# A recommender tower with three cross layers on one core: the layout of its rows in DRAM, and the order of its loads

## The chip, the cores and the metric

The kernel runs on one core of one Trainium2 chip. The metric is device time in microseconds; lower is better. One execution was also recorded by the hardware profiler, and all times inside the kernel are counted from the start of that execution's span.

## The reference, cut to what matters

512 samples look up one row of 16 numbers in each of 32 tables. Three cross layers follow, in float32, then a small network of three matrix products.

```python
def cin(x0, Ws, bs):                       # x0: 512 x 32 fields x 16
    h, xs = x0, []
    for i in range(3):
        z = (x0[:, :, None, :] * h[:, None, :, :]).reshape(B, F * G, E)
        y = relu(einsum('oc,bce->boe', Ws[i], z) + bs[i][None, :, None])   # 128 channels
        if i != 2: x_keep, h = y[:, :64], y[:, 64:]
        else:      x_keep, h = y, y
        xs.append(x_keep)
    return jnp.sum(jnp.concatenate(xs, axis=1), axis=2)
h = jnp.concatenate([cin(e, ...), dense_ctx], axis=1)
h = relu(h @ W_top1 + b_top1); h = relu(h @ W_top2 + b_top2); y = h @ W_top3
```

Layer 0 crosses 32 x 32 fields, layers 1 and 2 cross 32 fields with 64 channels.

## The kernel before, in words

The batch is cut into 16 chunks of 32 samples; a chunk is 512 columns (32 samples by 16 numbers). The products z of a layer are formed as tiles of 128 rows by 512 columns. A tile of layers 1 and 2 is the 64 channels of h, twice, times a tile of x_rot that holds the 32 fields in a shifted order; 16 such tiles cover 32 x 64 pairs. x_rot has three slots, a chunk each. Two tiles are a group, so a layer has eight groups (g from 0 to 7).

There are three kinds of group (KINDS, "SPSDSSDP" and "SPDSPSDS"). For P, VectorE (DVE) makes the product in float32 and TensorE (PE) multiplies it in float32. For S, VectorE makes it into `rough`, ScalarE (ACT) rounds it to `high_S`, and GpSimd (POOL) subtracts to get `low_S`; TensorE takes three products of the parts. For D the subtraction is VectorE's. Each layer has four S, two D and two P groups.

Layer 0 takes products of x_rot with `x_still`, copied by ScalarE to PSUM as `x_near` (`bring_near`, L607). It uses four full tiles and a fifth product of 32 partitions only (L471 on VectorE, L692 on TensorE).

Work goes in 17 steps (s from 0 to 16). Step s does layer 1 of chunk s (called layer index 0 in the code: `make(s, k, edge, 0, g)`), then layer 0 of chunk s+1, then layer 2 of chunk s-1 (index 1). GpSimd's order in a step is: `number_rows` (L387), four low_S of index 0, then one chunk's eight lookups (`look_up`, L393, indirect DMAs from the tables into `emb`), then four low_S of index 1. Chunks 0, 1 and 2 are looked up ahead of the steps, chunk 3 in step 0, none in step 1, and chunk s+2 in steps 2 to 13. The number of rows for a chunk waits for the store of the chunk that had its slot.

SyncE issues all other transfers, in order. For each chunk it waits for the lookups, stores `emb` three times into DRAM (`scratch`, three copies of 32 rows of 2 KB, one DMA each, L299), waits for `s_store`, then loads `x_still` (L322, or L333 for chunk 0) and the 16 tiles in 32 DMAs of 128 KB (L315: two tiles, 32 partitions each), in two parts, tiles 0 to 5 and the rest. A part waits until layer 2 of the chunk that had the slot has been made. In the start (chunk 0) only two copies are stored ahead of the first loads, and the third behind tiles 0 to 7. For chunks 1 and 2 the order is: store, wait, x_still (after PE's layer 0 of the chunk ahead), tiles.

ScalarE's order matters for the start. In step 1 it rounds the first three groups, then calls `bring_near(2)`, which waits for x_still and for the first part of the tiles of chunk 2, and only then (n == 3) hands on h of chunk 0's layer 1 and rounds the remaining groups:

```python
if edge == 1 and n == 3:
    act.wait_ge(s_used[0], NG)
    hand_on(0, 1, True)
    keep(0, 1, True)
round_high(s, edge, 0, g)
if n == (len(groups) - 1 if edge == 0 else NEAR_AFTER) and ...:
    bring_near(s + 1, i + (k + 1) // SLOTS, (k + 1) % SLOTS)
```

TensorE starts with eight passes that only keep it busy (`keep_warm`, L737), released by the first store.

Of the kernel before, what the change touches and what calls it, by code (L numbers as in the profile page):

```python
# [36 lines left out]
P = 128  # L37
B, F, E = 512, 32, 16
O = 128
# [9 lines left out]
S0 = [0, 8, 1, 9]  # L49
T = F * G // P  # L50
T0 = 4
TD, QD = 4, 1
REPS = 3
# [23 lines left out]
SLOTS = 3  # L77
STEPS = CHUNKS + 1
LAST_STEP = STEPS - 1
assert (STEPS - 5) % SLOTS == 0  # L80
# [3 lines left out]
assert max(S0) + 2 * (PART_0 - 1) + F <= 2 * F  # L84
# [56 lines left out]
def dlrm_tower(nc, ids, tables, dense, w0a, w0b, w0d, w_plain, w_split, cin_bias,  # L141
               top1, top1d, top2, bias2, top3, scratch, out):
    with ExitStack() as ctx:
# [19 lines left out]
        w0_sb = sb("w0_sb", [P, T0, O])  # L163
        w0d_sb = sb("w0d_sb", [P, O])
# [11 lines left out]
        w0t_sb = before_x[:, 0:T0 * O].rearrange("p (t o) -> p t o", o=O)  # L176
        w_stage = before_x[:, T0 * O:T0 * O + len(SPLIT) * GT * O]
# [26 lines left out]
        s_store3 = sem("s_store3")  # L204
# [33 lines left out]
        def over_steps(eng, step):  # L238

            for s in range(2):  # L240
                step(s, 0, s, s)
            with eng.Fori(0, (STEPS - 5) // SLOTS) as j:
                for s in range(2, 2 + SLOTS):
                    step(j * SLOTS + s, j + s // SLOTS, s % SLOTS, None)
            for s in range(STEPS - 3, STEPS):
                step(s, s // SLOTS, s % SLOTS, s)
# [9 lines left out]
        SHIFT16 = slice(F * QD, F * QD + F)  # L256

        def pieces(t0, t1):

            return -(-(t1 - t0) // GT)  # L260

        def loads(i, k):


            return 16 * ((Q * pieces(0, PART) + 1) * (i + 1)
                         - (k == 0) * (Q * (pieces(0, PART) - pieces(T0 + 1, PART_0)) + 1))

        def late_loads(i, k):

            return 16 * Q * (pieces(PART, T) * (i + 1) - (k == 0) * (pieces(PART, T) - pieces(PART_0, T)))  # L270

        def stored(c):

            return 16 * (REPS * (c + 1) - 1)

        def still(c):

            v = scratch[c, 0:F, :]
            return bass.AP(v.tensor, v.offset, [[0, Q], [C, F], [1, C]])

        def windows(c, row, tiles):

            v = scratch[c, row:row + F, :]
            return bass.AP(v.tensor, v.offset, [[C, F], [2 * C, tiles], [1, C]])

        @block.sync
        def _(sp):
# [3 lines left out]
            sp.dma_start(w0d_sb[SHIFT16, :], w0d).then_inc(s_w0, 16)  # L291
# [3 lines left out]

            def store(c, k, reps=range(REPS), done=s_store):

                for rep in reps:
                    sp.dma_start(scratch[c, F * rep:F * rep + F, :].rearrange("r (q n) -> q r n", q=Q),  # L299
                                 emb[:, k, :, :].rearrange("p j e -> p (j e)")).then_inc(done, 16)  # L300

            def store_all(c, i, k):

                sp.wait_ge(s_gather[k], 16 * JC * (i + 1))
                store(c, k)
# [3 lines left out]
            def load(c, k, t0, t1, done):  # L309


                for t in range(t0, t1, GT):
                    for q in (0, 2, 1, 3):
                        n = min(GT, t1 - t)
                        sp.dma_start(x_rot[F * q:F * q + F, k, t:t + n, :],  # L315
                                     windows(c, S0[q] + 2 * t, n)).then_inc(done, 16)

            def fetch(c, i, k, part, prior):

                t0, t1 = ((0, PART), (PART, T))[part]  # L320
                if part == 0:
                    sp.dma_start(x_still[:, :], still(c)).then_inc(s_x[k][0], 16)  # L322
                if prior:

                    sp.wait_ge(s_made[1], made(c - SLOTS, 1, t1 // GT - 1))
                load(c, k, t0, t1, s_x[k][part])


            sp.wait_ge(s_gather[0], 16 * JC)
            store(0, 0, range(2))  # L330
# [552 lines left out]
```

## Time and profile before

| | us |
|---|---|
| median of 3 runs (551.37 to 552.82) | 551.6 |
| the profiled execution, whole | 551.59 |
| its span, on which the rows lie | 549.8 |
| TensorE busy (matmul) | 503.2 |
| VectorE busy | 440.8 |
| GpSimd busy | 429.1 |
| ScalarE busy | 288.5 |
| moved by DMA | 79.54 MB, 145 GB/s on average |

Busy is time inside instructions; the idle time in front of an instruction is charged to what released it. An engine whose share is below 100% can still set the pace of a stretch, if what lies between its instructions is its own issue time. SPq is SyncE's queue: its times are those of issuing a DMA, not of the transfer.

### The profile page before, as it was taken

What the parts mean: (1) busy time and instruction counts of PE and PEld (TensorE: products, weight loads), DVE (VectorE), ACT (ScalarE), POOL (GpSimd) and SP (SyncE); (2) the same over time, 40 slices, a digit from 0 to 9 for tenths busy, and PEclk for the clock granted to TensorE, in tenths of its full rate; (3) what the DMA queues carried; (4) which work ended last, traced back from release to release, by engine and by line L of the source; (5) the groups of instructions that cost most, each with busy time, mean ns of one, the idle gap of its engine ahead of it and who ended that gap; (6) DMA issues with size and microseconds to landing.
All of it is one profiled execution on the core that took longest, in us unless ns stands there. A gap on an engine that the chain in (4) does not pass through costs nothing.

```text
span 549.8 us, 6737 instructions
## 1 busy us (share of the span) xinstructions
PE 503.2 (92%) x1674; PEld 315.3 (57%) x1674; DVE 440.8 (80%) x407; ACT 288.5 (52%) x329; POOL 429.1 (78%) x276
## 2 busy tenths in 40 slices
PE   0486849999999999999999999999999999999997
PEld 0134425666657575757575656566666657574666
DVE  0255457999899979998999999998989898984650
ACT  2033153747484837575665647474747483834531
POOL 6877343889898999989898989898989896752550
PEclk9987787999999999999999999999999999999996
DMA  6579591574939292939585776758493939200000
GB/s 201 126 214 258 139 261 35 130 216 82 251 79 263 55 260 66 261 78 219 124 200 136 170 167 168 175 137 206 109 234 80 255 75 261 92 4 0 1 0 0
DMA packets 55621, 79.54 MB, mean 145 GB/s; under 512 B 11123, under 2 KB 19987, under 8 KB 55478
## 3 DMA queue, kind: packets, MB, share of 16 engines
q1 hardware_dynamic: 51510, 78.31, 56.7%
q0 software_dynamic: 4096, 1.06, 1.8%
q8 instruction: 6, 0.10, 0.1%
q14 instruction: 9, 0.07, 0.0%
HBM read 76.18 MB, written 3.15 MB: 144 GB/s over the span
## 4 chain that ended last, share of the span: by engine, by line
POOL 41%; PE 21%; issue 20%; DMA 9%; SPq 8%; ACT 1%; POOLq 0%; DVE 0%
POOL low_S L403 24%; POOL emb L393 16%; SPq L315 6%; DMA scratch<-emb 5%; DMA emb<-in_tables,rows_sb 3%; PE y L716 2%; PE y L726 2%; PE side L716 2%; PE y L728 2%; PE y L727 2%; PE side L789 2%; SPq L299 2%; PE side L726 1%; PE side L728 1%; PE side L727 1%
## 5 line engine op out<-in xcount | busy, mean ns | idle before, releaser
L403 POOL TENSOR_TENSOR low_S<-rough,high_S 128x1024 fp32r<-128x1024 f32 x128 | 302.7, 2394 | 63.3 <-ACT high_S L599 63.1
L599 ACT ACTIVATE high_S<-rough 128x1024 fp32r<-128x1024 f32 x128 | 134.3, 1056 | 42.6 <-DVE rough L486 39.5
L393 POOL DMA_INDIRECT emb<-in_tables,rows_sb x128 | 123.9, 968 | 37.0 <-issue 36.0
L494 DVE TENSOR_TENSOR low_D<-rough_d,high_D 128x1024 fp32r<-128x1024 f32 x64 | 78.3, 1223 | 29.9 <-ACT high_D L599 29.4
L486 DVE TENSOR_TENSOR rough<-x_rot,side 128x1024 f32<-128x1024 f32 x64 | 77.7, 1213 | 13.6 <-ACT side L568 11.0
L599 ACT ACTIVATE high_D<-rough_d 128x1024 fp32r<-128x1024 f32 x64 | 65.8, 1028 | 32.7 <-PE side L728 23.2
L486 DVE TENSOR_TENSOR rough<-x_rot,h 128x1024 f32<-128x1024 f32 x64 | 77.8, 1215 | 1.7 <-ACT h L568 1.3
L688 PE MATMUL side<-prod,w_sb 128*128 128x512 f32 x128 | 62.0, 629 | 6.8 <-DVE prod L465 6.8
L726 PE MATMUL side<-high_S,w_high 128*128 128x512 f32 x120 | 59.8, 498 | 7.7 <-POOL low_S L403 7.7
L716 PE MATMUL y<-prod,wp_sb 128*128 128x512 f32 x136 | 65.7, 605 | 0.3 <-DVE prod L486 0.3
L568 ACT ACTIVATE kept<-side,cb_sb 64x512 f32<-64x512 f32 x31 | 21.2, 683 | 79.9 <-PE side L728 79.5
L726 PE MATMUL y<-high_S,w_high 128*128 128x512 f32 x136 | 55.7, 410 | 6.8 <-POOL low_S L403 6.8
L716 PE MATMUL side<-prod,wp_sb 128*128 128x512 f32 x120 | 58.0, 607 | 0.0
L727 PE MATMUL y<-low_S,w_high 128*128 128x512 f32 x136 | 53.7, 395 | 0.0
L728 PE MATMUL y<-high_S,w_low 128*128 128x512 f32 x136 | 53.6, 394 | 0.0
L728 PE MATMUL side<-high_S,w_low 128*128 128x512 f32 x120 | 47.5, 396 | 0.0
L727 PE MATMUL side<-low_S,w_high 128*128 128x512 f32 x120 | 47.3, 394 | 0.0
L688 PEld LDWEIGHTS side<-prod,w_sb 128*128 128x128 f32 x128 | 25.5, 202 | 35.2 <-issue 28.6
L726 PE MATMUL y<-high_D,w_high 128*128 128x512 f32 x68 | 40.2, 591 | 3.2 <-DVE low_D L494 3.2
L716 PEld LDWEIGHTS y<-prod,wp_sb 128*128 128x128 f32 x136 | 24.2, 189 | 31.8 <-issue 29.8
L465 DVE TENSOR_TENSOR prod<-x_rot,side 128x1024 f32<-128x1024 f32 x30 | 35.2, 1215 | 7.4 <-ACT side L607 7.4
L486 DVE TENSOR_TENSOR prod<-x_rot,h 128x1024 f32<-128x1024 f32 x32 | 38.8, 1213 | 1.8 <-PE side L716 1.8
(66 smaller groups left out, 683.1 us busy)
## 6 DMA issues: line engine op xcount, KB each, us to landing
x_rot<-scratch SPq DMA_DIRECT2D x508, 128.0 KB, 5.1
x_still<-scratch SPq DMA_DIRECT2D x16, 256.0 KB
scratch<-emb SPq DMA_DIRECT2D x48, 64.0 KB
emb<-in_tables,rows_sb POOLq DMA_INDIRECT x128
x_rot<-in_w_split SPq DMA_DIRECT2D x1, 1536.0 KB, 9.0
x_rot<-in_top SPq DMA_DIRECT2D x2, 512.0 KB
wp_sb<-in_w_plain SPq DMA_DIRECT2D x1, 512.0 KB, 9.7
x_rot<-scratch SPq DMA_DIRECT2D x8, 64.0 KB, 5.0
```

The lines of the kernel that those rows point to most:

```text
L315: sp.dma_start(x_rot[F * q:F * q + F, k, t:t + n, :], windows(c, S0[q] + 2 * t, n)).then_inc(done, 16)
L393: nc.gpsimd.indirect_dma_start(out=emb[:, k, j, :], out_offset=None, in_=tables, in_offset=bass.IndirectOffsetOnAxis(ap=rows_sb[:, k, j:j ...
L403: nc.gpsimd.tensor_tensor(low["S"][:, at, :, :], rough[:, slot("rough S", layer, g), :, :], high["S"][:, at, :, :].bitcast(F32), ALU.subtr ...
L465: nc.vector.tensor_tensor(prod[:, slot("P", -1, g), :, :], x_rot[:, k, GT * g:GT * g + GT, :], twice(near), ALU.mult).then_inc(s_made0, 1)
L486: nc.vector.tensor_tensor(dst, x_rot[:, (k - layer) % SLOTS, GT * g:GT * g + GT, :], twice(h[layer][:, :]), ALU.mult).then_inc(s_made[laye ...
L494: nc.vector.tensor_tensor(low["D"][:, at, :, :], rough_d[:, :, :], high["D"][:, at, :, :].bitcast(F32), ALU.subtract).then_inc(s_low["D"][ ...
L599: nc.scalar.activation(high[kind][:, slot(f"parts {kind}", layer, g), :, :], src, ACT.Copy).then_inc(s_high[layer], 1)
L688: mm = nc.tensor.matmul(y[0][:, :], w0_sb[:, GT * g + t, :], prod[:, slot("P", -1, g), t, :], start=g == 0 and t == 0, stop=False)
L716: mm = nc.tensor.matmul(total, wp_sb[:, OF["P"].index((l, g)), t, :], prod[:, slot("P", l, g), t, :], start=start and t == 0, stop=stop an ...
L726: nc.tensor.matmul(total, w_hi, hi, start=start and t == 0, stop=False)
L727: nc.tensor.matmul(total, w_hi, lo, start=False, stop=False)
L728: mm = nc.tensor.matmul(total, w_lo, hi, start=False, stop=stop and t == GT - 1)
```

## The change

Rows of a chunk in DRAM: 9 half blocks of 16 rows, in the order 0, 1, 1, 0, 1, 0, 0, 1, 0 of the two halves of the fields, 144 rows in place of 96. Tile t is then rows t to t+127: partition p holds row p+t, so that any number of tiles in sequence is one contiguous run for each partition, and one DMA over 128 partitions loads them. A chunk is loaded in two DMAs (tiles 0 to 5, 6 to 15) and x_still in four of 64 KB (its quarters start at rows 0, 39, 0, 40). It is stored in three DMAs: three half-block pairs by one DMA of 128 partitions with three copies, two copies of the first half by 64 partitions, one of the second by 64 partitions.

Lookups: step s looks up chunk s+3, for s from 0 to 12, in the slot that the step leaves free. Layer 0: the fifth tile is a full one of 128 partitions, on VectorE and TensorE; the weights of pairs that occur twice are zero.

```diff
-S0 = [0, 8, 1, 9]
+HALF = F // 2
+BLOCKS = [0, 1, 1, 0, 1, 0, 0, 1, 0]
+ROWS = HALF * len(BLOCKS)
+STILL = [0, 39, 0, 40]
...
+            def store(c, i, k):
+
+                sp.wait_ge(s_gather[k], 16 * JC * (i + 1))
+                rows = emb[:, k, :, :].rearrange("p (a j) e -> p a (j e)", a=1)
+                for part, first, times in ((slice(0, P), 0, 3), (slice(0, G), 5, 2), (slice(G, P), 2, 1)):
+                    n = part.stop - part.start
+                    sp.dma_start(blocks(c, first, 3, times, n),
+                                 rows[part, :, :].to_broadcast([n, times, JC * E])).then_inc(s_store, 16)
+
+            def load_still(c, done):
+
+                for q in range(Q):
+                    sp.dma_start(x_still[F * q:F * q + F, :], scratch[c, STILL[q]:STILL[q] + F, :]).then_inc(done, 16)
+
+            def load(c, k, t0, t1, done):
+
+                sp.dma_start(x_rot[:, k, t0:t1, :].rearrange("p t n -> p (t n)"),
+                             windows(c, t0, t1 - t0)).then_inc(done, 16)
+
+            def fetch(c, k):
+
                 sp.wait_ge(s_store, stored(c))
...
+                sp.wait_ge(s_made[1], made(c - SLOTS, 1, PART // GT - 1))
+                load(c, k, 0, PART, s_x[k][0])
+
+                sp.wait_ge(s_used[-1], NG0 * c)
+                load_still(c, s_x[k][0])
+                sp.wait_ge(s_made[1], made(c - SLOTS, 1, NG - 1))
+                load(c, k, PART, T, s_x[k][1])
+
+
+            store(0, 0, 0)
 
             sp.wait_ge(s_store, stored(0))
-            sp.dma_start(x_still[:, :], still(0)).then_inc(s_start[0], 16)
             load(0, 0, 0, GT, s_start[0])
+            load_still(0, s_start[0])
             load(0, 0, GT, T0 + 1, s_start[1])
             load(0, 0, T0 + 1, PART_0, s_x[0][0])
-            store(0, 0, range(2, REPS), s_store3)
...
             load(0, 0, PART_0, T, s_x[0][1])
 
+            store(1, 0, 1)
+
             sp.wait_ge(s_store, stored(1))
+            load(1, 1, 0, PART, s_x[1][0])
 
             sp.wait_ge(s_used[-1], NG0)
-            fetch(1, 0, 1, 0, False)
-            fetch(1, 0, 1, 1, False)
-            store_all(2, 0, 2)
+            load_still(1, s_x[1][0])
+            load(1, 1, PART, T, s_x[1][1])
+            store(2, 0, 2)
+
+            sp.wait_ge(s_store, stored(2))
+            load(2, 2, 0, PART, s_x[2][0])
+
+            sp.wait_ge(s_wlow, 1)
+            load(2, 2, PART, T, s_x[2][1])
+
             sp.wait_ge(s_used[-1], NG0 * 2)
...
+            load_still(2, s_x[2][0])
+            store(3, 1, 0)
+            with sp.Fori(1, (CHUNKS - 1) // SLOTS) as i:
                 for k in range(SLOTS):
...
+                    fetch(i * SLOTS + k, k)
+                    store(i * SLOTS + k + 1, i + (k + 1) // SLOTS, (k + 1) % SLOTS)
...
             def step(s, i, k, edge):
 
-                ahead = 3 if edge == 0 else 2 if edge is None else 0
-                k2 = (k + ahead) % SLOTS
+                c, ahead = s + SLOTS, edge is None or edge + SLOTS < CHUNKS
                 if ahead:
-                    number_rows(s + ahead, k2)
+                    number_rows(c, k)
...
-                nc.vector.tensor_tensor(x_still[SHIFT16, :], x_rot[SHIFT16, k, TD, :], near[SHIFT16, :],
-                                        ALU.mult).then_inc(s_made0, 1)
+                nc.vector.tensor_tensor(x_still[:, :], x_rot[:, k, T0, :], near, ALU.mult).then_inc(s_made0, 1)
...
-                nc.tensor.matmul(y[0][:, :], w0d_sb[SHIFT16, :], x_still[SHIFT16, :],
+                nc.tensor.matmul(y[0][:, :], w0_sb[:, T0, :], x_still[:, :],
                                  start=False, stop=True).then_inc(s_used[-1], 1)
...
-            pe.wait_ge(s_store, 16 * 2)
+            pe.wait_ge(s_store, stored(0))
```

## Rows read from the trace of the kernel before

**Rows 1.** The page: busy time of each engine, its share and instruction count

```profile
PE 503.2 (92%) x1674; PEld 315.3 (57%) x1674; DVE 440.8 (80%) x407; ACT 288.5 (52%) x329; POOL 429.1 (78%) x276
```

**Rows 2.** Waits from 115 to 448 us: total, times, longest

```profile
POOL emb L393 <- issue: 27.3, 95, 0.3
...
ACT side L607 <- DMA x_rot<-scratch: 6.8, 7, 1.6
...
PE y L726 <- POOL low_S L403: 6.4, 12, 0.6
```

**Rows 3.** Timeline of POOL, steps 1 to 3: start, length, form, idle before

```profile
80.70 4.69 POOL L403 TENSOR_TENSOR low_S<-rough,high_S 128x1024 fp32r<-128x1024 f32 x2 [8.17 <-ACT high_S L599]
94.06 4.69 POOL L403 TENSOR_TENSOR low_S<-rough,high_S 128x1024 fp32r<-128x1024 f32 x2 [8.67 <-ACT high_S L599]
99.78 4.76 POOL L403 TENSOR_TENSOR low_S<-rough,high_S 128x1024 fp32r<-128x1024 f32 x2 [1.03 <-ACT high_S L599]
...
115.22 0.96 POOL L393 DMA_INDIRECT emb<-in_tables,rows_sb  x1
116.48 0.94 POOL L393 DMA_INDIRECT emb<-in_tables,rows_sb  x1 [0.31 <-issue]
...
124.92 9.45 POOL L403 TENSOR_TENSOR low_S<-rough,high_S 128x1024 fp32r<-128x1024 f32 x4
```

**Rows 4.** The chain that ended last: first lookup of step 13 (start, length)

```profile
433.27 0.96 POOL emb L393
```

**Rows 5.** Timeline of POOL behind its last lookup

```profile
442.98 18.88 POOL L403 TENSOR_TENSOR low_S<-rough,high_S 128x1024 fp32r<-128x1024 f32 x8
```

**Rows 6.** Timeline of PE, steps 13 and 14, around layer 0

```profile
442.48 1.98 PE L716 MATMUL y<-prod,wp_sb 128*128 128x512 f32 x4
...
446.84 0.39 PE L728 MATMUL y<-high_S,w_low 128*128 128x512 f32 x1
447.79 0.50 PE L726 MATMUL y<-high_S,w_high 128*128 128x512 f32 x1 [0.56 <-POOL low_S L403]
...
466.82 3.60 PE L688 MATMUL side<-prod,w_sb 128*128 128x512 f32 x8
470.35 1.12 PE L692 MATMUL side<-x_still,w0d_sb 32*128 32x512 f32 x2
471.40 1.98 PE L716 MATMUL y<-prod,wp_sb 128*128 128x512 f32 x4
```

**Rows 7.** Timeline of ACT in the start

```profile
54.51 0.60 ACT L607 ACTIVATE side<-x_still 128x512 f32<-128x512 f32 x1 [4.55 <-DMA x_rot<-scratch]
...
70.06 1.03 ACT L599 ACTIVATE high_D<-rough_d 128x1024 fp32r<-128x1024 f32 x1
76.99 0.60 ACT L607 ACTIVATE side<-x_still 128x512 f32<-128x512 f32 x1 [5.90 <-DMA x_rot<-scratch]
```

**Rows 8.** Timeline of SyncE's queue in the start: times of issue

```profile
14.48 1.31 SPq L299 DMA_DIRECT2D scratch<-emb  x2
18.40 0.61 SPq L333 DMA_DIRECT2D x_still<-scratch  x1
...
28.57 4.04 SPq L299 DMA_DIRECT2D scratch<-emb  x4
...
65.09 16.01 SPq L315 DMA_DIRECT2D x_rot<-scratch  x32
```

**Rows 9.** DMA from 70 to 82 us: x_rot loads of chunk 2

```profile
DMA packets 1922, 3.17 MB, mean 264 GB/s; under 512 B 383, under 2 KB 383, under 8 KB 1921
```

**Rows 10.** DMA from 6 to 10 us: the load of the weights w_split

```profile
DMA packets 241, 1.46 MB, mean 365 GB/s; under 512 B 43, under 2 KB 74, under 8 KB 148
...
q1 hardware_dynamic: 181, 1.45, 92.7%
```

**Rows 11.** DMA from 26 to 36 us: rate in 40 slices; stores from the eighteenth slice on

```profile
GB/s 215 316 240 301 287 283 326 236 221 273 242 305 223 301 217 264 254 125 90 86 94 119 84 86 84 84 86 88 84 88 107 92 115 137 326 322 340 242 254 238
```

**Rows 12.** Timeline of DVE in step 0: its wait for tiles 8 to 15

```profile
43.56 1.22 DVE L486 TENSOR_TENSOR rough<-x_rot,side 128x1024 f32<-128x1024 f32 x1 [2.66 <-DMA x_rot<-scratch]
```

More of the change, by code:

```diff
@@ L48 @@
 CHUNKS = B // BC
-S0 = [0, 8, 1, 9]
 T = F * G // P
 T0 = 4
-TD, QD = 4, 1
-REPS = 3
+HALF = F // 2
+BLOCKS = [0, 1, 1, 0, 1, 0, 0, 1, 0]
+ROWS = HALF * len(BLOCKS)
+FIELD = [HALF * BLOCKS[row // HALF] + row % HALF for row in range(ROWS)]
+assert all({*FIELD[p:p + T], *FIELD[p + G:p + G + T]} == {*range(F)} for p in range(G))
+STILL = [0, 39, 0, 40]
 GT = 2
@@ L241, in over_steps @@
                 step(s, 0, s, s)
-            with eng.Fori(0, (STEPS - 5) // SLOTS) as j:
+            with eng.Fori(0, (STEPS - 8) // SLOTS) as j:
                 for s in range(2, 2 + SLOTS):
                     step(j * SLOTS + s, j + s // SLOTS, s % SLOTS, None)
-            for s in range(STEPS - 3, STEPS):
+            for s in range(STEPS - 6, STEPS):
                 step(s, s // SLOTS, s % SLOTS, s)
@@ L255, in dlrm_tower, with blocks @@
         HAND = [slice(G, P), slice(0, G)]
-        SHIFT16 = slice(F * QD, F * QD + F)
-        def pieces(t0, t1):
-            return -(-(t1 - t0) // GT)
         def loads(i, k):
[L265 to L270, printed above, removed]
+            return 16 * ((Q + 1) * (i + 1) - Q * (k == 0))
         def stored(c):
[L274 to L279, printed above, removed]
+            return 16 * STORES * (c + 1)
         def windows(c, row, tiles):
-            v = scratch[c, row:row + F, :]
-            return bass.AP(v.tensor, v.offset, [[C, F], [2 * C, tiles], [1, C]])
+            v = scratch[c, row:row + 1, :]
+            return bass.AP(v.tensor, v.offset, [[C, P], [1, tiles * C]])
+        def blocks(c, first, apart, times, parts):
+            v = scratch[c, HALF * first:HALF * first + 1, :]
+            return bass.AP(v.tensor, v.offset, [[C // Q, parts], [HALF * apart * C, times], [1, C // Q]])
         @block.sync
@@ L309, in load @@
[L309 to L326, printed above, removed]
@@ L363, in _ @@
-            for c in range(CHUNKS // SLOTS * SLOTS, CHUNKS):
-                sp.wait_ge(s_used[-1], NG0 * c)
-                store_all(c, c // SLOTS, c % SLOTS)
-                fetch(c, c // SLOTS, c % SLOTS, 0, True)
-                fetch(c, c // SLOTS, c % SLOTS, 1, True)
+                    fetch(i * SLOTS + k, k)
+                    store(i * SLOTS + k + 1, i + (k + 1) // SLOTS, (k + 1) % SLOTS)
+            for c in range((CHUNKS - 1) // SLOTS * SLOTS, CHUNKS):
+                fetch(c, c % SLOTS)
+                if c + 1 < CHUNKS:
+                    store(c + 1, (c + 1) // SLOTS, (c + 1) % SLOTS)
@@ L435, in _ @@
         def _(dve):
[L437 to L440 removed]
+            dve.wait_ge(s_w0, 32)
+            nc.vector.tensor_tensor(w0_sb[:, :, :], w0_sb[:, :, :], w0t_sb[:, :, :], ALU.add).then_inc(s_w0ready, 1)
             dve.wait_ge(s_whigh, 1)
@@ L458, in layer0 @@
                     if first:
-                        dve.wait_ge(s_start[g], 16 * (Q * pieces(GT, T0 + 1) if g else Q + 1))
+                        dve.wait_ge(s_start[g], 16 * (1 if g else Q + 1))
                     last = last_user("P", c - 1, edge, -1, g)
```

76 lines of the change are left out of this document (27 added, 49 removed).

## The prediction, as it was made before the changed kernel ran

> **What bounds the kernel now.** I read the page first [rows 1]: TensorE is busy 92% of the span and GpSimd 78%, which points at TensorE. The waits of the steady stretch say otherwise [rows 2]. There GpSimd's only idle time is "issue", 95 times 0.3 us between its lookups, while TensorE waits for GpSimd's low_S once in each of 12 steps. GpSimd's timeline makes it plain [rows 3]: the lookups start at 115.22 and the first low_S behind them at 124.92, 9.7 us; eight low_S at 2.36 us are 18.9; numbering the rows some 0.2. That sums to 28.9 us, and a step lasts (433.27 - 115.22) / 11 = 28.91 us [rows 3, 4]. So GpSimd is full, with its issue time counted, in every step that has lookups, steps 2 to 13. Behind its last lookup (442.98, [rows 5]) TensorE sets the pace.
>
> The start is set by something else: data. In step 1 ScalarE is ready for `bring_near(2)` at 71.1 and waits until 76.99 for chunk 2's x_still and first tiles [rows 7]. Its queue holds the hand-on of chunk 0 behind that, so GpSimd's next low_S comes at 80.70 (8.2 us idle) [rows 3]. I call the end of this wait t; it is 77.0 now. From there to the first lookup of step 2 it is 115.22 - 76.99 = 38.2 us.
>
> The span before is then t + 38.2 + 11 steps of 28.91 (318.0) + lookups 9.7 + tail 106.8 (549.8 - 442.98) = 549.7, against 549.8 measured [rows 3, 5].
>
> **Lookups moved to step 1.** The change takes no lookup away; it moves the twelve bound steps from 2 to 13 to 1 to 12. Step 1 gets 9.7 us of lookups. GpSimd ends its third and fourth low_S at 85.4 = t + 8.4 and is idle 8.67 us to 94.06 [rows 3]. The lookups end at t + 18.1, 1.0 us late for that instruction; the two low_S there end at t + 22.8, where the next one starts anyway (99.78 = t + 22.8). Cost 0.1 us; if the cover were gone, it would be 9.7 (the bounds). Step 13 loses its lookups and becomes TensorE's. TensorE's own step is 471.40 - 442.48 = 28.9, less the hole between 447.07 (the start 446.84 plus 0.23) and 447.79, 0.7: 28.2 [rows 6].
>
> **Fifth full tile.** Layer 0 takes 471.40 - 466.82 = 4.58 us on TensorE, of which the 32-partition product 1.05 [rows 6]. A full tile goes as the other four, 3.53 / 4 = 0.88, so 0.2 to 0.3 us less; I take 0.3. Bounds 0 and 0.5. In the bound steps it only makes TensorE's wait longer. It counts in steps 13 and 14. On VectorE the product keeps its 512 columns, so I cost the extra partitions at nothing.
>
> **The tail and the steady stretch.** Span = t + 38.3 + 10 x 28.91 (289.1) + 9.7 + 27.9 (step 13 without lookups) + 106.8 - 0.3 = t + 471.5. With t unchanged this is 548.5: the steady part of the change is worth only 1.2 us. The 27 fewer DMAs per chunk save some 13 us of SyncE's issue time (0.5 us each, [rows 8]), but they hide now: ScalarE waits for loads only 6.8 us in seven waits of the stretch [rows 2], off GpSimd's path. The new waits of `fetch` stand in SyncE's queue with the load of tiles 6 to 15 and the next chunk's store behind them; all of these are released a step ahead of their use. GpSimd's row numbering waits for the store of chunk s in step s, a store issued in step s-1 or earlier, so I cost it at nothing; were it late, GpSimd itself would stand.
>
> **The rate of the loads.** So all hangs on t. Three chunks must come from DRAM before it, each 16 x 0.262 + 0.262 = 4.46 MB. The old loads run at 264 GB/s; of 1922 packets 1539 carry 2 KB and 383 are the short ones that end a DMA on each engine [rows 9]. SyncE issues 32 DMAs in 16.0 us [rows 8], which is 262 GB/s too, so issue and engines are matched. In the new form a partition's run is 12 or 20 KB, and there are six DMAs in place of 33. The nearest row is the load of w_split, 12 KB runs: 365 GB/s, at 92.7% of the engines' time, so 390 at full [rows 10]. The tile rows are read from a small region that overlaps between partitions, which w_split is not. Bounds: 264 (nothing gained, as the region is the limit) and 390. I take 360, nearer the 12 KB row, because run length is what changes.
>
> The Trainium skill ("DMA: Bandwidth & Descriptors", Bandwidth) measures 341 GB/s for one DMA of 1 MB and 138 for one of 64 KB, and advises batches of 1 MB and more. By its 341 the three chunks would take 2 us more than by 360. The trace agrees in direction: 365 against 264.
>
> **The stores.** They grow from 0.197 to 0.295 MB per chunk, all 512-byte pieces. Stores move at about 87 GB/s even when the engines have nothing else [rows 11], so 3.4 us per chunk; chunk 0's first store had 0.131 MB and took 14.48 to 18.40 [rows 8]. With 0.164 MB more: 18.40 + 1.9 = 20.3 us. This is a loss of 1.9 us at once. From all of this the start runs like this, with 1.25 us from issue to first data (18.40 to about 19.65) and data in the order of issue:
>
> - chunk 0: data 21.5 to 33.9 (4.46 / 0.36 = 12.4). The first two tiles and x_still (0.79 MB) are there by about 24.5, not 27.1.
> - store of chunk 1 behind it: 37.3, seen at 37.7; chunk 1: 39.0 to 51.4. Its x_still is there at 45, when ScalarE comes for it; it now waits until 54.51 [rows 7].
> - store of chunk 2: 54.8, seen 55.2; chunk 2: 56.4 to 68.8.
> - x_still of chunk 2 is now issued last, behind both loads of tiles: landed at t = 69.6.
>
> In short t = 32.5 + 13.4 / rate (MB and MB/us). The other thing that could hold t is ScalarE itself. It is ready at 71.1 now. The waits for data in step 0 that fall away are 4.55 us (L607) [rows 7] and 2.66 on VectorE [rows 12], layer 0 of chunk 1 may run in fewer gaps,, and the first store costs 1.9: 71.1 - 4.6 - 2.7 + 1.9 = 65.7, and 62 if those gaps go. Data is later, so data decides.
>
> Order of landing: the Trainium skill ("DMA: Bandwidth & Descriptors", Queues, rings and completion order) says that each DMA engine consumes its ring in order, while completion is not first in, first out. The trace agrees with the first: four stores issued from 28.57 drain only once the loads ahead are through, at about 30.3 [rows 8, 11].
>
> **Sum.** 69.6 + 471.5 = 541.1 us of span. The profiled execution took 551.59 against its span of 549.8 and the median of 551.6, so 1.8 is added: **542.9 us**, 8.7 less than before (1.6%).
>
> **Rivals.**
> 1. *The start's queue is no faster (the other side).* Place: x_still of chunk 2 at the end of SyncE's queue, behind three chunks and larger stores. At 264 GB/s t = 83.3 and the time is 556.6, 0.9% slower. For it: the old loads fill their engines (264 GB/s as a mean over 12 us), from the same sort of region, and x_still was at the head of its chunk and is now at its tail. Against: the 365 of 12 KB runs. It decides below 13.4 / (78.3 - 32.5) = 0.293: under 293 GB/s the change costs time; 0.3% slower (553.3) is reached at 282, 0.3% faster (549.9) at 304.
> 2. *Data is in time.* If x_still does not have to stand behind all tiles, or loads reach 390 and stores overlap them, t is ScalarE's own 62 to 65.7: 62 + 471.5 + 1.8 = 535.3, up to 539.0.
> 3. *The lookups in step 1 are not hidden.* If VectorE and ScalarE come sooner after t than they do now, low_S of layer 2 queues behind the lookups; up to 9.7 us of loss, 552.6 at full rate. Against: TensorE's work between t and t + 17 is the same.
> 4. *TensorE is the bound in the steady steps.* Then the full tile takes 0.3 us from each of 12 steps, 3.6 in all: 539.3. Against: GpSimd has no idle time but issue [rows 2, 3].
>
> **Chances.** Forecast (325 GB/s, a tenth under my value, to 390: 540.2 to 547.0) 0.50. A rate between 282 and 325: 0.17, of which 0.10 faster (547.0 to 549.9) and 0.07 within 0.3%. Rival 1 below 282 GB/s, up to 556.6 at 264: 0.14. Rival 2: 0.10. Rival 3: 0.07, of which 0.02 faster, 0.02 same, 0.03 slower. Rival 4: 0.02. Faster by over 0.3% (what a measurement can tell from nothing): 0.50 + 0.10 + 0.10 + 0.02 + 0.02 = 0.74; same 0.09; slower 0.17. The likeliest case has its own range, 540.2 to 547.0. For 8 in 10 I go down to rival 2, 535.5, and up to 555, most of the way to rival 1.
>
> **What would show it.** In the changed profile: loads at 330 to 390 GB/s with packets above 8 KB; the first store seen at 20.3; L607 of step 1 starting near 69.6 behind a DMA; lookups of step 1 some 8.5 us behind it, those of step 2 near 108; steps of 28.9 from step 2 to 12 with lookups; one of about 28 behind. Wrong would make it: a rate under 304; steady steps of another length than 28.9, as from longer low_S or lookups; or a step 1 and 2 in which TensorE takes longer than now behind t.

## The result and the profile after

The changed kernel takes 534.07 us (median of 4 runs, 533.09 to 535.31), the kernel before, on the same chip, 552.07 us (551.37 to 552.82). The ratio is 0.9675, 95% interval 0.9647 to 0.9703. That is 18.0 us less, where 8.7 were forecast, and 1.4 us under the low end of the predicted range. The profiled execution took 533.41 us around a span of 531.6.

On a second chip the changed kernel took 534.09 us, in a form whose trace shows no difference (`store_four`, below), and the kernel before took 547.13 (546.09 to 553.05); the ratio there is 0.9774 [0.9713, 0.9834]. So the new kernel repeats, and the old one differs between the chips by 4.9 us. Of that, 3.2 us can be the clock of the tail, shown below; the rest stays open.

The page answers to [rows 1] with the same picture. The waits from 102 to 395 us answer to [rows 2]. Their columns are the total, the times and the longest.

```profile
PE 488.4 (92%) x1674; PEld 311.5 (59%) x1674; DVE 437.2 (82%) x405; ACT 288.3 (54%) x329; POOL 429.3 (81%) x276
```

```profile
POOL emb L381 <- issue: 24.0, 84, 0.3
...
PE y L709 <- POOL low_S L391: 6.9, 10, 0.7
```

GpSimd again has no idle time but its own issue, and TensorE waits once a step for low_S, now in 10 steps. ScalarE's waits for loads, 6.8 us in [rows 2], are gone from the list. They were off GpSimd's path.

GpSimd's timeline answers to [rows 3 to 5]. Its columns are start, length, form, and idle time before with what ended it.

```profile
68.25 4.70 POOL L391 TENSOR_TENSOR low_S<-rough,high_S 128x1024 fp32r<-128x1024 f32 x2 [7.34 <-ACT high_S L582]
73.09 0.96 POOL L381 DMA_INDIRECT emb<-in_tables,rows_sb  x1
...
82.80 9.45 POOL L391 TENSOR_TENSOR low_S<-rough,high_S 128x1024 fp32r<-128x1024 f32 x4
...
101.97 0.95 POOL L381 DMA_INDIRECT emb<-in_tables,rows_sb  x1 [0.16 <-issue]
...
391.00 0.96 POOL L381 DMA_INDIRECT emb<-in_tables,rows_sb  x1 [0.16 <-issue]
...
400.72 18.88 POOL L391 TENSOR_TENSOR low_S<-rough,high_S 128x1024 fp32r<-128x1024 f32 x8
```

The lookups of step 1 now run from 73.09, and eight low_S follow without a gap. Steps 2 to 12 start from 101.97 to 391.00: ten intervals of 28.90 us. The last lookups end at 400.72, 130.9 us before the end.

ScalarE's timeline of the start answers to [rows 7]. Its waits for the data of chunks 1 and 2 were 4.55 and 5.90 us.

```profile
44.90 0.60 ACT L590 ACTIVATE side<-x_still 128x512 f32<-128x512 f32 x1
...
64.54 0.60 ACT L590 ACTIVATE side<-x_still 128x512 f32<-128x512 f32 x1 [5.47 <-DMA x_still<-scratch]
```

The first wait is gone and the second is still there: data decides t, which is now 64.54. SyncE's queue (times of issue) answers to [rows 8].

```profile
14.69 1.82 SPq L295 DMA_DIRECT2D scratch<-emb  x3
17.84 0.35 SPq L305 DMA_DIRECT2D x_rot<-scratch  x1
...
31.61 1.71 SPq L295 DMA_DIRECT2D scratch<-emb  x3
34.79 0.33 SPq L305 DMA_DIRECT2D x_rot<-scratch  x1
...
41.97 1.72 SPq L295 DMA_DIRECT2D scratch<-emb  x3
49.48 0.82 SPq L305 DMA_DIRECT2D x_rot<-scratch  x2
51.96 1.85 SPq L301 DMA_DIRECT2D x_still<-scratch  x4
```

L305 is the first load behind each store, so its start is when the store is seen: 17.84, 34.79 and 49.48 us. The transfers themselves are in the DMA view. The first group is from 53 to 59 us, the loads of chunk 2's tiles, and answers to [rows 9]; the second is from 30 to 36 us (rate in 40 slices), with chunk 1's three stores from the sixteenth slice to the twenty-eighth, and answers to [rows 11].

```profile
DMA packets 239, 2.57 MB, mean 428 GB/s; under 512 B 48, under 2 KB 91, under 8 KB 91
...
q1 hardware_dynamic: 164, 2.55, 101.3%
```

```profile
GB/s 451 451 556 225 130 31 127 151 17 11 14 10 0 0 0 31 34 243 352 341 287 79 113 205 168 7 62 140 17 0 0 0 41 10 3 0 0 0 573 737
```

The loads run at 428 GB/s where 264 were seen before and 360 predicted. The large store runs at 243 to 352 GB/s where stores ran at about 87.

Where the 18.2 us of span went, from these rows:

| | before | after | difference |
|---|---|---|---|
| span start to t | 76.99 | 64.54 | -12.45 |
| t to the first lookup of step 2 | 38.23 | 37.43 | -0.80 |
| bound steps behind it, at 28.90 | 11 (318.05) | 10 (289.03) | -29.0 |
| the last lookups | 9.71 | 9.72 | 0 |
| from there to the end | 106.82 | 130.88 | +24.1 |

The last row is a step at TensorE's pace more, 27.65 us (428.87 to 456.52 in TensorE's timeline below), less 0.3 from layer 0 and 3.3 at the end of the kernel. The 0.80 us of the second row need not be the change: in `before_store16` and `before_warm`, which keep the old lookups, the same stretch is 37.36 and 36.73 us.

### The profile page after: what moved, and what is told of

Same layout as the page of the kernel before. It is cut to its first block, busy times and chain, and to the rows that moved or that the text cites. A ratio compares the mean times of both kernels' runs of the same rounds, so it can differ in the third digit from the quotient of the medians.

```text
span 531.6 us, 5642 instructions
## 1 busy us (share of the span) xinstructions
PE 488.4 (92%) x1674; PEld 311.5 (59%) x1674; DVE 437.2 (82%) x405; ACT 288.3 (54%) x329; POOL 429.3 (81%) x276
## 4 chain that ended last, share of the span: by engine, by line
POOL 47%; PE 25%; issue 23%; DMA 2%; ACT 1%; DVE 0%; POOLq 0%; SPq 0%; DVEq 0%
POOL low_S L391 26%; POOL emb L381 21%; PE y L699 3%; PE y L709 3%; PE y L711 3%; PE y L710 3%; DMA x_still<-scratch 2%; PE side L671 2%; PE side L699 2%; PE side L709 2%; PE side L711 2%; PE side L710 2%; PE side L772 2%; PE side L739 1%; PE side L737 1%
## 5 line engine op out<-in xcount | busy, mean ns | idle before, releaser
L582 ACT ACTIVATE high_D<-rough_d 128x1024 fp32r<-128x1024 f32 x64 | 65.7, 1027 | 34.0 <-PE side L711 26.1
L699 PE MATMUL y<-prod,wp_sb 128*128 128x512 f32 x136 | 64.2, 594 | 0.5 <-DVE prod L469 0.5
L671 PE MATMUL side<-prod,w_sb 128*128 128x512 f32 x128 | 57.7, 593 | 1.0 <-DVE prod L449 1.0
L699 PE MATMUL side<-prod,wp_sb 128*128 128x512 f32 x120 | 56.4, 592 | 0.0
L709 PEld LDWEIGHTS y<-high_S,w_high 128*128 128x128 f32 x136 | 25.6, 188 | 28.5 <-POOL low_S L391 23.6
L699 PEld LDWEIGHTS y<-prod,wp_sb 128*128 128x128 f32 x136 | 25.5, 189 | 27.8 <-issue 26.6
L671 PEld LDWEIGHTS side<-prod,w_sb 128*128 128x128 f32 x128 | 24.0, 189 | 26.4 <-issue 23.8
```

The lines of the kernel that those rows point to most:

```text
L582: nc.scalar.activation(high[kind][:, slot(f"parts {kind}", layer, g), :, :], src, ACT.Copy).then_inc(s_high[layer], 1)
L671: mm = nc.tensor.matmul(y[0][:, :], w0_sb[:, GT * g + t, :], prod[:, slot("P", -1, g), t, :], start=g == 0 and t == 0, stop=False)
L699: mm = nc.tensor.matmul(total, wp_sb[:, OF["P"].index((l, g)), t, :], prod[:, slot("P", l, g), t, :], start=start and t == 0, stop=stop an ...
L709: nc.tensor.matmul(total, w_hi, hi, start=start and t == 0, stop=False)
```

## The experiments

The kernels run on the same chip as the kernel before; its median stands with each group. Two theories on the loads went in: that long pieces make them fast (mine), and that their number does. What they left over led to a third, the partitions that one load covers.

**How the loads are cut.** One function of the changed kernel is edited, with the counts that its semaphores wait for. All parts of the computation stay. The cut below is shortened and shows the six variants one under the other; each run has one of them. Before: 547.13 us for the first two, 548.85 for the next two, 548.26 for the last two.

```diff
-                sp.dma_start(x_rot[:, k, t0:t1, :]..., windows(c, t0, t1 - t0))
+                # one_tile: 128 partitions, one tile each
+                for t in range(t0, t1): sp.dma_start(x_rot[:, k, t:t + 1, :]..., windows(c, t, 1))
+                # small_loads: 32 partitions q, two tiles; quad_loads: four tiles
+                for t in range(t0, t1, 2 or 4):
+                    for q in range(Q): sp.dma_start(x_rot[F * q:F * q + F, k, t:t + n, :]..., ...)
+                # quarter_loads: 32 partitions, all tiles of a part
+                for q in range(Q): sp.dma_start(x_rot[F * q:F * q + F, k, t0:t1, :]..., ...)
+                # half_tiles: 128 partitions, half a tile
+                for t in range(t0, t1):
+                    for n in (0, C // 2): sp.dma_start(x_rot[:, k, t, n:n + C // 2], ...)
+                # half_parts: 64 partitions, all tiles of a part
+                for p in (0, G): sp.dma_start(x_rot[p:p + G, k, t0:t1, :]..., ...)
```

> The changed kernel, but each tile of x_rot is loaded by a DMA of its own over 128 partitions: 16 DMAs of 256 KB with runs of 2 KB per chunk, not two with runs of 12 and 20 KB. Theory A (long runs give the rate): loads fall from about 420 GB/s to between 264 and 320, three chunks take 3 to 5 us more each, 543 to 549. Theory C (few DMAs, not long runs, give the rate: the short closing packets are what is saved): 16 DMAs keep most of it, 535 to 539.

> The changed kernel, but the tiles are loaded in 32 DMAs of 128 KB per chunk (two tiles, 32 partitions), as before, with runs of 4 KB now. Theory A and C both expect the old pace of SyncE's issue and of the closing packets: near 265 GB/s at the most, three chunks 5 us slower each, 546 to 552. A rival that puts the gain on the order of the start and the stores alone expects 534 to 537.

> The changed kernel with tiles loaded in DMAs of four tiles by 32 partitions: 20 DMAs of 128 to 256 KB per chunk with runs of 4 to 8 KB. In the run with one tile per DMA (16 of 256 KB, runs of 2 KB) loads kept near 390 GB/s, in the one with 32 DMAs of 128 KB they fell to about 250. If the number of DMAs sets the rate: near 400 in stretches of 256 KB DMAs, 536 to 540 as a whole. If the spread over 128 partitions is what counts and 32 partitions are slow: near 260, 545 or more.

> The changed kernel with each load cut into four by partitions: 8 DMAs of 384 and 640 KB per chunk with runs of 12 and 20 KB. If the number of DMAs sets the rate: as the changed kernel, 534 to 536. If a DMA over 32 partitions is slower whatever its size: 540 or more.

> The changed kernel with each of its 16 loads of a chunk's tiles cut in two: 32 loads of 128 KB, each over all 128 partitions, in pieces of 1 KB. If the spread over the 128 partitions alone sets the rate, the rate is held only by SyncE's issue (128 KB each 0.45 to 0.6 us, 220 to 290 GB/s), ScalarE's wait for x_still ends at 72 to 80 us, and the time is 541 to 549 us. If the number of loads or the length of the pieces sets it, as in the kernel with 32 loads over 32 partitions (248 GB/s, wait over at 82.99, 552.7 us), the result is that one again or worse: 551 us or more. I expect the first, with the wait over near 76 and 545 us.

> The changed kernel with its loads of a chunk cut over 64 partitions each: 4 loads of 0.75 and 1.25 MB, in pieces of 12 and 20 KB. With 128 partitions such pieces moved at 410 to 420 GB/s, with 32 at 213. If the number of partitions of a load sets the rate in proportion to the partitions up to some bound, 64 move at 300 to 420 GB/s, ScalarE's wait for x_still ends at 64.5 to 72 us, and the time is 534 to 543 us. If anything under all 128 partitions is slow, it is 213 again: the wait ends near 90 and the time is 558 to 561 us. I expect the first, nearer to 540 us.

What the DMA view shows while chunk 2 is loaded: `one_tile`, `small_loads`, `quad_loads` and `half_tiles` from 53 to 59 us, `quarter_loads` and `half_parts` from 50 to 58. The q1 rows are packets, MB and the share of the 16 engines' time. In this order:

```profile
DMA packets 1253, 2.14 MB, mean 357 GB/s; under 512 B 173, under 2 KB 220, under 8 KB 1253
...
q1 hardware_dynamic: 1159, 2.12, 97.0%
```

```profile
DMA packets 668, 1.50 MB, mean 250 GB/s; under 512 B 244, under 2 KB 310, under 8 KB 668
...
q1 hardware_dynamic: 536, 1.47, 96.4%
```

```profile
DMA packets 362, 1.33 MB, mean 221 GB/s; under 512 B 142, under 2 KB 202, under 8 KB 206
...
q1 hardware_dynamic: 240, 1.29, 98.8%
```

```profile
DMA packets 1864, 1.46 MB, mean 244 GB/s; under 512 B 250, under 2 KB 1864, under 8 KB 1864
...
q1 hardware_dynamic: 1706, 1.42, 79.6%
```

```profile
DMA packets 368, 1.92 MB, mean 240 GB/s; under 512 B 128, under 2 KB 160, under 8 KB 288
...
q1 hardware_dynamic: 320, 1.90, 111.0%
```

```profile
DMA packets 348, 1.85 MB, mean 232 GB/s; under 512 B 113, under 2 KB 143, under 8 KB 271
...
q1 hardware_dynamic: 298, 1.84, 107.2%
```

The rate at full share is worked out from the q1 rows: MB, by the length of the window, by the share. A share above 100% cannot be exact. Over 16 us (70 to 86 us) the shares of `quarter_loads` and `half_parts` are 103.3 and 100.2%, and they move 3.46 and 3.37 MB: 216 and 211 GB/s without any division. The kernel before, from 70 to 82 us as in [rows 9], has 3.15 MB at 105.8%, which is 248 GB/s at full share:

```profile
q1 hardware_dynamic: 1921, 3.15, 105.8%
```

| | partitions of a load | loads of a chunk's tiles | pieces, KB | GB/s at full share | t, us | time, us | ratio |
|---|---|---|---|---|---|---|---|
| changed kernel | 128 | 2 | 12, 20 | 420 | 64.54 | 534.07 | 0.9675 |
| `one_tile` | 128 | 16 | 2 | 364 | 67.39 | 537.20 | 0.9812 [0.9762, 0.9862] |
| `half_tiles` | 128 | 32 | 1 | 297 | 80.46 | 549.94 | 1.0021 [0.9985, 1.0058] |
| `half_parts` | 64 | 4 | 12, 20 | 215 | 91.15 | 561.85 | 1.0224 [1.0145, 1.0302] |
| `small_loads` | 32 | 32 | 4 | 254 | 82.99 | 552.74 | 1.0088 [1.0044, 1.0132] |
| `quad_loads` | 32 | 20 | 4, 8 | 218 | 85.18 | 556.17 | 1.0149 [1.0087, 1.0212] |
| `quarter_loads` | 32 | 8 | 12, 20 | 214 | 89.75 | 560.65 | 1.0217 [1.0152, 1.0282] |

The table is read in pairs. `quarter_loads` and `half_parts` have the pieces of the changed kernel, full engines and half its rate. `one_tile` has the 2 KB pieces of the kernel before and 364 GB/s. So length is not what halves the rate, and neither is number: with 32 partitions, 8 loads are slower than 32, and 16 loads over 128 partitions lose only 3 us of t. `one_tile` had landed in the range of the theory of number (535 to 539); `quad_loads` and `quarter_loads` missed that theory's ranges by 16 and 25 us. `small_loads` also answers a rival that gives the gain to the stores and the order of the start alone: it expected 534 to 537, and 552.74 came. The partitions that one load covers set the rate, in two levels: all 128 give up to 420, and 64 give no more than 32, about 215.

I had expected 64 to lie between; that miss is what points at the cause. The Trainium skill ("SBUF — State Buffer", Door 1: The DMA port swizzle) says that a transfer's bandwidth depends on how many of 16 ports its partitions reach, that partitions 0 to 31 and 0 to 63 both reach the same eight, and gives 218 GB/s for eight and 436 for sixteen, as what large transfers approach. The trace agrees: 214 to 218 and 420. The 254 of `small_loads`, and the 248 of the kernel before, lie above that; that their many short loads overlap would explain it, but no run shows it. The Trainium skill ("SBUF — State Buffer", "Can I just issue two DMAs to hit both halves?") says that two loads, one to each half, do not add up; `half_parts` is that case, at 215. No run loads 64 partitions spread over both halves, so that ports decide, and not the plain number of partitions, rests on the Trainium skill and not on a run.

`half_tiles` is slow for another reason, and my expectation for it was 5 us low. Its engines are busy only 79.6% of the time. SyncE's queue shows why:

```profile
60.63 16.03 SPq L316 DMA_DIRECT2D x_rot<-scratch  x32
76.71 1.82 SPq L309 DMA_DIRECT2D x_still<-scratch  x4
```

32 loads take 16.03 us to issue, 0.50 us each, so 262 GB/s is the most that loads of 128 KB can reach from this queue. The kernel before had both limits at once: full engines at 248 GB/s, and 32 loads in 16.01 us [rows 8]. `half_tiles` lifts only the one of the engines and is no faster than it. That comparison is not clean, as x_still of chunk 2 stands last in its queue and stood first in the old one.

**The stores.** The kernel before gets the new order of partitions in `emb` (samples inside fields in place of fields inside samples) and a plain 128-partition pattern for its stores. Before: 549.39 us.

```diff
-                    sp.dma_start(scratch[c, F * rep:F * rep + F, :].rearrange("r (q n) -> q r n", q=Q),
+                    sp.dma_start(bass.AP(v.tensor, v.offset, [[C // Q, P], [1, C // Q]]),
```

> The kernel before with its three stores per chunk of 64 KB each, but in the new order of partitions, so that the DRAM side is 128 pieces in sequence and not 4 by 32. Theory A (the new order alone makes a store quick, 16 DMA engines for 4): a store of 64 KB moves at 300 GB/s or more in place of 87, the first loads are issued near 17.5 us and not at 18.4, and the kernel gains 0.5 to 1.5 us. Theory B (it was the larger number of bytes per DMA that did it): no change in the rate of the stores.

It took 546.88 us, ratio 0.9983 [0.9945, 1.0022], with t = 74.39. The interval holds no change at all, so the time neither shows nor refutes the gain of 0.5 to 1.5 us; the trace has to decide. The rates are those of 15 to 17 us in 40 slices, the two stores of chunk 0. The queue is below it.

```profile
GB/s 0 0 0 0 0 0 0 0 0 0 0 0 143 236 307 338 205 72 10 0 0 61 184 276 338 257 154 41 0 0 0 0 0 0 0 0 0 0 0 0
```

```profile
14.76 0.82 SPq L300 DMA_DIRECT2D scratch<-emb  x2
16.82 0.72 SPq L334 DMA_DIRECT2D x_still<-scratch  x1
```

Each of the two stores peaks at 338 GB/s. They are seen at 16.82 in place of 18.40 [rows 8], and t is 2.6 us earlier. In the kernel before, the stores at about 87 GB/s [rows 11] use a quarter of the engines' time; this is from 31 to 33 us:

```profile
DMA packets 306, 0.18 MB, mean 91 GB/s; under 512 B 48, under 2 KB 274, under 8 KB 306
...
q1 hardware_dynamic: 254, 0.17, 26.1%
```

The Trainium skill ("DMA: Bandwidth & Descriptors", Why a DMA increments its semaphore by 16 and not by 1) says that the slowest dimension of a transfer's patterns decides how many of the 16 engines share it, the largest number up to 16 that divides it. The old pattern's slowest dimension is 4, and 26.1% is about 4 engines of 16: the trace agrees. I also cut the new stores' DRAM pattern into 4 by 32:

```diff
-            return bass.AP(v.tensor, v.offset, [[C // Q, parts], [HALF * apart * C, times], [1, C // Q]])
+            return bass.AP(v.tensor, v.offset, [[parts // 4 * C // Q, 4], [C // Q, parts // 4],
+                                                [HALF * apart * C, times], [1, C // Q]])
```

> The changed kernel with the same stores, bytes and rows, but each written with a slowest dimension of 4 in place of 128 on the DRAM side, as the stores before had it. Theory A (the new store is quicker because it runs on 16 DMA engines and not on 4): a store drops to the old rate near 87 GB/s, the first one is seen at 20 us or later and not at 17.8, the three stores ahead of the wait for chunk 2 cost 2 us each, and the whole is 538 to 541. Theory B (the store is limited by the count of its DMAs or of its 512-byte pieces): unchanged, 534.

534.09 us against 547.13, with t = 64.05 and stores up to 353 GB/s: nothing changed in the trace. The edit probably came to the same pattern as before it, so this run says nothing on the rule. It stands as a second measurement of the changed kernel.

**The order at the end of the start's queue.** x_still of chunk 2 goes ahead of tiles 6 to 15:

```diff
             load(2, 2, 0, PART, s_x[2][0])
+            sp.wait_ge(s_used[-1], NG0 * 2)
+            load_still(2, s_x[2][0])
             sp.wait_ge(s_wlow, 1)
             load(2, 2, PART, T, s_x[2][1])
-            sp.wait_ge(s_used[-1], NG0 * 2)
-            load_still(2, s_x[2][0])
```

> The changed kernel with one move: for chunk 2 the four x_still loads are issued behind the first part of the tiles and ahead of tiles 6 to 15. Theory (data that stands behind all tiles of chunk 2 sets the end of ScalarE's wait in step 1, now 64.5 us): the wait of 5.5 us goes, ScalarE copies near 59 us, and the whole falls by 4 to 6 us to 528 to 530. Rival (the wait is filled by something equally late: low_S on GpSimd or tiles 6 to 15): no change, 533 to 535.

It took 529.69 us (529.21 to 529.75), against 547.13 a ratio of 0.9669 [0.9625, 0.9713]. That beats both kernels.

```profile
53.42 1.72 SPq L301 DMA_DIRECT2D x_still<-scratch  x4
55.19 0.42 SPq L305 DMA_DIRECT2D x_rot<-scratch  x1
```

```profile
60.56 0.60 ACT L590 ACTIVATE side<-x_still 128x512 f32<-128x512 f32 x1
```

There is no idle time before `bring_near(2)`: ScalarE itself decides now, at 60.56, and the first lookup of step 2 comes at 98.03, 37.5 us behind it. The tail of the queue was worth 4 us.

In the changed kernel the store of chunk 1 is issued at 31.61 only. Its last lookup ran on GpSimd from 25.11 to 26.41, and the bulk loads of chunk 0 stop at about 31; the lookups of this stretch take up to 6.6 us to land. This is that lookup in GpSimd's timeline:

```profile
25.11 1.30 POOL L381 DMA_INDIRECT emb<-in_tables,rows_sb  x1 [0.30 <-issue]
```

I tried to make this queue shorter, in `still_first`, by moving half of chunk 2's lookups behind step 0's first four low_S:

```diff
+                if edge == 0:
+                    look_up(2, range(JC // 2, JC))
```

> The kernel with x_still of chunk 2 ahead of tiles 6 to 15, and besides the last four lookups of chunk 2 made in step 0 behind the four low_S and not ahead of them. GpSimd's first low_S waits for its own lookups now (36.8 us, where high_S is there at 32.3). Theory (with data in time, GpSimd's lookups ahead of step 0 are the next bound of the start): low_S begins near 32.5, ScalarE copies chunk 2's x_still near 57 and not at 60.6, the whole is 526 to 528. Rival (the later gather delays chunk 2's store and tiles by as much): 529 to 532.

533.15 us against 548.85, 0.9702 [0.9657, 0.9746]. The store of chunk 2 moved from 42.33 to 50.17, and ScalarE waits 4.24 us for x_still again, with t = 61.41 for 60.56. The mechanism of the rival was right (a later gather, a later store), at 0.9 us of t; the median lies above its range too. Between the two profiled executions the spans differ by 4.0 us, and 3.2 of these are the low clock of the tail that is told of below, which this profile has and that of `still_first` has not. The medians are 3.5 us apart, and how many of the other executions had that clock is not shown.

**The lookups.** They were moved alone in the kernel before (549.39 us), and put back alone in the changed one.

```diff
-                ahead = 3 if edge == 0 else 2 if edge is None else 0
+                ahead = 3 if edge is None or edge + 3 < CHUNKS else 0
```

> The kernel before with the lookups alone moved: three chunks ahead, in steps 0 to 12 in place of 0 and 2 to 13. By the working of the prediction the time of ScalarE's wait in step 1 stays at 77 us, the lookups of step 1 hide in GpSimd's idle 8.7 us, and one bound step of 28.9 becomes one of 28.2: 1 to 2 us less than before. Rival (lookups in step 1 are not hidden): 2 to 9 us more.

> The changed kernel with the lookups where they were before (two chunks ahead in steps 2 to 13, none in step 1). If the move is worth only the one bound step and the idle time in step 1: 535 to 537. If loads in the start gain by lookups that are made sooner: more than 538.

`before_lookups` took 550.3 us, 0.9985 [0.9952, 1.0018]: no loss of 2 to 9 us, and a gain of 1 to 2 us is too small for this interval. Its GpSimd:

```profile
81.33 4.69 POOL L403 TENSOR_TENSOR low_S<-rough,high_S 128x1024 fp32r<-128x1024 f32 x2 [12.06 <-ACT high_S L598]
86.17 0.96 POOL L393 DMA_INDIRECT emb<-in_tables,rows_sb  x1 [0.15 <-issue]
...
95.88 9.44 POOL L403 TENSOR_TENSOR low_S<-rough,high_S 128x1024 fp32r<-128x1024 f32 x4
...
115.16 0.96 POOL L393 DMA_INDIRECT emb<-in_tables,rows_sb  x1 [0.15 <-issue]
```

Eight lookups more stand ahead of step 2, and its own start at 115.16 where they started at 115.22 [rows 3]. They are hidden. The two profiled executions both have the low clock in their tail, and their spans are 549.8 and 548.6 us, 1.2 less. `lookups_late` took 536.72 us, 0.9755 [0.9701, 0.981], with t = 64.19 and the first lookup of step 2 at 101.69, where the changed kernel has 64.54 and 101.97. Its tail clock was the low one, so 3.2 us of its profiled 535.4 are not from the lookups; what is left of the move is about 1 us, near the 1.2 predicted. That rests on one profile of each; the medians (536.72 and 534.07) come from different chips.

**The fifth product.** TensorE takes it from 32 of the 128 partitions (this leaves out the products of the other 96). Before: 549.39 us.

```diff
-                nc.tensor.matmul(y[0][:, :], w0_sb[:, T0, :], x_still[:, :],
+                nc.tensor.matmul(y[0][:, :], w0_sb[0:F, T0, :], x_still[0:F, :],
```

> The changed kernel, but the fifth product of layer 0 on TensorE reads 32 partitions only, as before (it leaves 96 rows of products out, so the output is another). By the working the full tile is worth 0.3 us in the two steps that TensorE bounds and nothing in the twelve that GpSimd bounds: 534 to 535.5. Rival (TensorE bounds the steady steps): 12 times 0.3 and more, 537.5 to 539.

It took 536.67 us, ratio 0.9755 [0.9699, 0.9811], between the two expected ranges, with the low tail clock again: 3.2 us of its profiled span of 535.2. What decides is the length of its steps. The first lookups of steps 2 and 12 start at 102.10 and 391.14, so its steps are 28.90 us too, and TensorE does not bound them. TensorE's timeline around it is first; the changed kernel's around both of its steps follows and answers to [rows 6].

```profile
428.21 1.12 PE L675 MATMUL side<-x_still,w_sb 32*128 32x512 f32 x2
429.26 1.99 PE L699 MATMUL y<-prod,wp_sb 128*128 128x512 f32 x4
```

```profile
428.87 1.88 PE L699 MATMUL y<-prod,wp_sb 128*128 128x512 f32 x4
...
452.23 3.59 PE L671 MATMUL side<-prod,w_sb 128*128 128x512 f32 x8
455.66 1.02 PE L675 MATMUL side<-x_still,w_sb 128*128 128x512 f32 x2
456.52 1.88 PE L699 MATMUL y<-prod,wp_sb 128*128 128x512 f32 x4
```

1.05 us from L675 to L699 with 32 partitions, 0.86 with 128. Layer 0 takes 4.29 us against 4.58: the 0.3 us of the prediction.

**The clock of the tail.** The last 12 us of TensorE, before and after. The columns are the stretch, its length, busy time and count, the granted clock, the DMA share and GB/s.

```profile
537.80:549.80 12.00, 9.20 (x40) 0.59 0.00 0
```

```profile
519.60:531.60 12.00, 9.22 (x56) 0.97 0.01 2
```

The clock, in shares of 2.4 GHz, was 1.00 in the 12 us ahead in both. Before, TensorE was at 0.50 (1.2 GHz) from about 540 us to its end, behind 3 us of products of 64 columns, and the same work at the end took 13.16 us (536.64 to 549.8) against 9.92 (521.68 to 531.6): 3.2 us. Of the 16 profiles of this study six show 0.59 to 0.63 in their last 12 us (the kernel before, `before_lookups`, `lookups_late`, `part_product`, `quarter_loads`, `split_lookups`) and ten 0.88 to 0.98, whatever was changed. I put an extra `keep_warm` in the tail of the kernel before:

```diff
                     nc.tensor.matmul(total, top1d_sb[:, cols], dense_sb[:, rows], start=False, stop=False)
+                    if n == 1:
+                        keep_warm(WARM_LAST, rough_d[:, 0, :])
                 keep_warm(WARM_LAST, rough_d[:, 0, :])
```

> The kernel before with two more passes that keep TensorE busy among the last products of 64 columns. Theory (in some executions TensorE's granted clock falls to its lower level for the last 10 us and costs 3.2 us, as in the profile of before and not in that of after; this made 3 of the 18 us): executions of 550 and more become rare, the median is 546.5 to 548.5, near the lower of the two groups of the kernel before plus 0.9. Rival (the spread of before comes from elsewhere): both groups stay, each 0.9 later.

547.91 us (545.39 to 550.79, 12 runs) against 548.85 (545.06 to 551.98, 17 runs), 0.9981 [0.9951, 1.001]. The runs above 551 us are gone, of which the kernel before had five in 17, and the clock of its last 12 us is 0.90. The median hardly moved. Executions of 550 us and more became rarer, 2 in 12 for 7 in 17. `before_store16`, at 0.97, needs 103.6 us from its last lookup to its end (439.4 to 543.0), where the kernel before needs 106.8 with the low clock. So the low clock at the end costs 3.2 us in the executions that have it; why one has it is open, and it explains less than half of the spread of the kernel before (545.06 to 551.98).

## Why the prediction was wrong, step by step

- **The frame held.** GpSimd as the bound of the steps with lookups, 28.9 us each; data as what ends the start; a TensorE step behind the last lookups (27.65 us for 27.9); 1.8 us around the span: each was as predicted. So was the direction, and that the steady part is worth about 1 us.
- **Lookups in step 1** were hidden (37.43 us from t to step 2, for 38.3). `before_lookups` shows it alone, and `lookups_late`, without them, needs 37.50. Rival 3 did not happen; nor did rival 4, as the steps stayed at 28.90.
- **Full tile**: 0.3 us, as predicted.
- **The rate of the loads was mis-sized**: 360 GB/s taken, at most 390 allowed, 407 to 428 measured (22 to 28 us and 53 to 59 us). The step that failed is "nearer the 12 KB row, because run length is what changes". What changed was the spread: 32 partitions to 128. With long pieces and 32 or 64 partitions (`quarter_loads`, `half_parts`) the rate is 215 and the change costs 2.2%. That is rival 1's place, 556.6 us at 264, with another cause. The w_split row could not tell the two apart: its load has 12 KB pieces and covers 128 partitions too (1536 KB in all), so it differs from the old loads in both. I also set the upper bound by it, and it was no bound.
- **The stores were mis-sized**: 87 GB/s carried over to stores of another pattern. [Rows 11] shows a rate, and I did not ask why the engines stood three quarters idle in it. The larger first store was to cost 1.9 us and gained 0.6 (seen at 17.84 for 20.3; 18.40 before).
- **What this makes of t**: predicted 69.6, measured 64.54. The marks on the way are the stores seen: 17.84 for 20.3 (-2.5), 34.79 for 37.7 (-2.9 in all), 49.48 for 55.2 (-5.7). Between the first two marks the faster loads and store of chunk 1 gained only 0.4, since the store waited for its lookups until 31.61. From the last mark to t it took 15.06 us for 14.4, in spite of the faster loads. The DMA view of 60 to 65 us, below the list, shows why: x_still, behind all tiles, moved at about 200 GB/s from 60.9 to 62.4 us, in four loads of 32 partitions each, and the wait ended 2 us behind that, where I had allowed 0.8. My formula with the measured rate, 32.5 + 13.4 / 0.42, gives 64.4 us, almost the 64.54 measured. That is luck: the stores took less than its 32.5 holds, and the wait for the lookups and the slow end took more.
- **ScalarE's own time** was 59.08 (64.54 less 5.47 of wait), under my 62 to 65.7. It did not decide, so this cost nothing, but it is why `still_first` gains 4 us. I had worked it out from ScalarE being ready at 71.1 us, and that figure is not a fixed one: `before_warm` has the same start as the kernel before, and ScalarE is ready at 67.3 there (76.59 less 9.32, second line below the list), 3.8 us sooner. The granted clock from 50 to 60 us was 0.92 in it and 0.67 in the kernel before; whether that is the cause is not shown. Rival 2 as told, data in time, is `still_first` and not this kernel.
- **The tail**: 134.4 predicted, 130.88 measured. Of the 3.5 us, 3.2 are TensorE's clock at the end, which I had not looked at. On the second chip, where the old kernel's runs begin at 546.09, the change is worth 13.0 us and not 18.0: 3.2 of the 5 us between them can be this clock, the rest is open.

```profile
GB/s 0 676 668 168 676 500 0 193 148 185 238 279 234 148 115 348 99 131 246 82 16 0 0 0 16 16 16 49 16 49 0 0 0 0 0 0 0 193 336 344
```

```profile
76.59 0.60 ACT L607 ACTIVATE side<-x_still 128x512 f32<-128x512 f32 x1 [9.32 <-DMA x_rot<-scratch]
```

Together: -5.1 (t), -0.9 (t to step 2), -3.5 (tail), from the 541.1 us of span to 531.6.

## What to carry to other kernels

Ask of every slow transfer how much of the engines' time it uses and which partitions one DMA covers, before its size: full engines at half the rate point to the partitions, partly idle ones to the pattern's slowest dimension or to the issuing queue. A layout in which one DMA covers all 128 partitions was worth redundant rows in DRAM here, 1.5 times as many. When the last transfer of a start sets the pace, look at what stands in front of it: moving 0.26 MB ahead of 2.6 MB gave 4 us.

## What the runs showed of the hardware that I had not expected

- One DMA over 64 partitions is as slow as over 32: 215 and 214 GB/s at full share, 420 over 128, all with pieces of 12 and 20 KB.
- With 128 partitions, pieces of 2 KB in loads of 256 KB still gave 364 GB/s, for 420 with 12 and 20 KB. With pieces of 1 KB in loads of 128 KB, the queue's 0.50 us per DMA is the limit, 262 GB/s.
- GpSimd's lookups of a chunk landed late while bulk loads ran, up to 6.6 us behind their issue: the last of chunk 1 left GpSimd at 26.41, and the store that waits for it was issued at 31.61.
- TensorE's granted clock fell from 1.00 to 0.50 in the last 10 us of some executions and not of others, for the same work: 3.2 us.
